# Graph attention scores: both blocks of every fourth lot summed on ScalarE, and one lot in four of left rows kept in DRAM in place of one in two

**Profiler page.** The page is one execution under the profiler, slowest core; times in us unless marked ns, Lnnn a source line. Parts: engine busy times, 40 slices in busy tenths (PEclk is TensorE's granted clock), DMA queues, the critical chain, the costliest instruction groups (busy, mean ns, idle before and its releaser), DMA issues. The chain is left out here.

```text
span 2400.0 us, 25874 instructions
## 1 busy us (share of the span) xinstructions
PE 1619.6 (67%) x6741; PEld 846.0 (35%) x6781; DVE 1670.9 (70%) x2945; ACT 747.4 (31%) x3438; POOL 1212.3 (51%) x1117
## 2 busy tenths in 40 slices
PE   6797899589332999938579876593049998116652
PEld 3343344344131566514234353241014443114431
DVE  7998962976964122225289999985879998747775
ACT  4137734421000111101067777664000000004542
POOL 0067777850067677734167667652025553046652
PEclk9898999589755999978799999897559999557885
DMA  4000000000051476530288888877028995138883
GB/s 149 0 2 2 2 2 1 2 6 1 0 211 54 158 246 222 156 88 3 91 288 283 271 272 276 265 230 160 0 107 300 309 312 180 45 106 303 312 296 135
DMA packets 139857, 350.60 MB, mean 146 GB/s; under 512 B 36015, under 2 KB 36271, under 8 KB 139338
## 3 DMA queue, kind: packets, MB, share of 16 engines
q0 software_dynamic: 69760, 178.12, 24.6%
q1 hardware_dynamic: 69978, 171.09, 20.6%
HBM read 290.84 MB, written 58.28 MB: 145 GB/s over the span
## 5 line engine op out<-in xcount | busy, mean ns | idle before, releaser
L600 POOL DMA_INDIRECT edge_low<-final_low,l_low_at x264 | 307.5, 1165 | 206.5 <-DVE l_low_at L889 126.4
L422 POOL DMA_INDIRECT edge_final<-final_low,final_at_i x264 | 270.2, 1023 | 261.4 <-PEq L262 134.6
L1495 POOL DMA_INDIRECT score_left<-gat_left,k_src_i x272 | 300.5, 1105 | 149.5 <-issue 57.1
L1615 ACT ACTIVATE score_spare<-score_prod 128x65 f32<-128x65 f32 x1088 | 262.6, 243 | 62.2 <-DVE score_prod L1659 61.8
L1598 PE MATMUL score_z<-gats_nxr,score_hot 128*128 x790 | 202.5, 396 | 106.0 <-DVE score_prod L1655 94.8
L1811 POOL DMA_INDIRECT agg_left<-gat_left,k_src_i x136 | 134.4, 988 | 237.3 <-ACTq L1794 138.7
L1844 PE MATMUL agg_acc<-agg_wx,agg_to 128*128 128x512 f32 x544 | 236.2, 597 | 0.0
L1615 ACT ACTIVATION_READ_ACCUMULATOR score_spare<-score_prod 128x1 f32 x1088 | 203.4, 187 | 0.0
L1655 DVE TENSOR_TENSOR score_prod<-score_left,score_z 128x1024 f32<-128x1024 f32 x136 | 165.3, 1216 | 41.9 <-DMA score_left<-gat_left,k_src_i 22.8
L1824 DVE TENSOR_TENSOR agg_wx<-agg_left,gat_alpha 128x1024 f32<-128x1024 f32 x136 | 165.9, 1220 | 6.6 <-DMA agg_left<-gat_left,k_src_i 6.6
L1659 DVE TENSOR_TENSOR score_prod<-score_prod,gats_att 128x1024 f32<-128x1024 f32 x136 | 165.4, 1216 | 0.0
(11 more groups left out here) (532 smaller groups left out, 3135.4 us busy)
## 6 DMA issues: line engine op xcount, KB each, us to landing
gat_kept<-score_left SPq DMA_DIRECT2D x68, 520.0 KB, 4.4
agg_left<-gat_kept SPq DMA_DIRECT2D x68, 520.0 KB, 4.2
moew_w<-in_L_ffn_W SPq DMA_DIRECT2D x16, 2048.0 KB
sig_w<-in_tile_table SPq DMA_DIRECT2D x8, 2048.0 KB
score_row<-edge_local SPq DMA_DIRECT2D x34, 256.0 KB, 5.1
tile_out<-tile_y SPq DMA_DIRECT2D x24, 256.0 KB, 5.6
score_left<-gat_left,k_src_i POOLq DMA_INDIRECT x272, 4.8
edge_low<-final_low,l_low_at POOLq DMA_INDIRECT x264, 2.1
```

The lines of the kernel that those rows point to most:

```text
L422: pool.indirect_dma_start(out=self.table, out_offset=bass.IndirectOffsetOnAxis(ap=self.at_i[:, c:c + 1], axis=0), in_=self.low[:, c, :], i ...
L600: pool.indirect_dma_start(out=low_t, out_offset=bass.IndirectOffsetOnAxis(ap=low_at[:, c:c + 1], axis=0), in_=low[:, c, :], in_offset=None ...
L1495: pool.indirect_dma_start(out=left[:, n % RING, u, :], out_offset=None, in_=table, in_offset=bass.IndirectOffsetOnAxis(ap=k.src_i[:, LOT * ...
L1615: i = act.activation(spare[:, h, :], prod[:, n % PRODS, 1, h, :], ACT.Copy, accum_out=alpha[:, out(n, 1)][:, h:h + 1])
```

**Starting point.**

| | before |
|---|---|
| median of 3 runs | 2404.07 us |
| profiled execution, its own time | 2401.69 us |
| its span in the trace | 2400.0 us |
| TensorE busy | 1619.6 us, 67% |
| VectorE busy | 1670.9 us, 70% |
| ScalarE busy | 747.4 us, 31% |
| GpSimd busy | 1212.3 us, 51% |
| scores: first gather to last accumulating activation | 1190.5 to 1652.9 us |
| sum: first gather to start of the last TensorE product | 1779.0 to 2029.4 us |

**Task.**

```python
x_l = (x @ W_l).reshape(n, H, C)
x_r = (x @ W_r).reshape(n, H, C)
m = jax.nn.leaky_relu(x_l[src] + x_r[dst], negative_slope=0.2)
alpha = jnp.einsum('ehc,hc->eh', m, att)
...                                   # softmax of alpha over the edges of one dst
out = jax.ops.segment_sum(w[:, :, None] * x_l[src], dst, num_segments=n)
```

**Change tried.** Two edits. In `gat_scores` every fourth lot (n % 4 == 2) has both its blocks summed by ScalarE, with sixteen activations in place of eight, and VectorE's `tensor_reduce` is left out for it; the scratch tile has a slot for each block. And the lots that are kept in DRAM are those with n % 4 == 3, 34 in place of 68; `gat_sum` gathers the other 102 with two indirect DMAs each, where it gathered 68.

```diff
+KEPT = 4
+
 def keeps(n):
-    return n % 2 == 1
+    return n % KEPT == KEPT - 1
+
+def whole(n):
+    return n % 4 == 2
+
+def halved(n):
+    return sum(not whole(i) for i in range(n))
...
-        spare = m.sb("spare", [P, H8, HE])
+        spare = m.sb("spare", [P, LOT, H8, HE])
...
-                        sp.dma_start(kept_t[n // 2, :, :], left[...]).then_inc(kept[n % RING], 16)
+                        sp.dma_start(kept_t[n // KEPT, :, :], left[...]).then_inc(kept[n % RING], 16)
...
-                    for h in range(H8):
-                        i = act.activation(spare[:, h, :], prod[:, n % PRODS, 1, h, :], ACT.Copy,
-                                           accum_out=alpha[:, out(n, 1)][:, h:h + 1])
+                    for u in range(0 if whole(n) else 1, LOT):
+                        for h in range(H8):
+                            i = act.activation(spare[:, u, h, :], prod[:, n % PRODS, u, h, :], ACT.Copy,
+                                               accum_out=alpha[:, out(n, u)][:, h:h + 1])
                     i.then_inc(second, 1)
...
                     if n >= PRODS:
-                        act.wait_ge(first, n - PRODS + 1)
+                        act.wait_ge(first, halved(n - PRODS + 1))
...
                 def total(n):
+                    if whole(n):
+                        return
                     dve.wait_ge(copied, n + 1)
                     dve.wait_ge(multd, n + 1)
                     dve.tensor_reduce(alpha[:, out(n, 0)], prod[:, n % PRODS, 0, :, :], AX.X, ALU.add).then_inc(first, 1)
...
-                        sp.dma_start(left[:, n % DEEP, :, :]..., kept_t[n // 2, :, :]).then_inc(got[n % DEEP], 16)
+                        sp.dma_start(left[:, n % DEEP, :, :]..., kept_t[n // KEPT, :, :]).then_inc(got[n % DEEP], 16)
...
-        kept_t = nc.dram_tensor("gat_kept", (LOTS // 2, P, LOT * XR), F32).ap()
+        kept_t = nc.dram_tensor("gat_kept", (LOTS // KEPT, P, LOT * XR), F32).ap()
```

More of the change, by code:

```diff
@@ L1562, in _ @@
                         sp.wait_ge(got[n % RING], 16 * LOT * (n // RING + 1))
-                        sp.dma_start(kept_t[n // 2, :, :], left[:, n % RING, :, :].rearrange("p u d -> p (u d)")).then_inc(kept[n % RING], 16)
+                        sp.dma_start(kept_t[n // KEPT, :, :], left[:, n % RING, :, :].rearrange("p u d -> p (u d)")).then_inc(kept[n % RING], 16)
                 for b in range(RING):
@@ L1801, in _ @@
                             sp.wait_ge(free, n - DEEP + 1)
-                        sp.dma_start(left[:, n % DEEP, :, :].rearrange("p u d -> p (u d)"), kept_t[n // 2, :, :]).then_inc(got[n % DEEP], 16)
+                        sp.dma_start(left[:, n % DEEP, :, :].rearrange("p u d -> p (u d)"), kept_t[n // KEPT, :, :]).then_inc(got[n % DEEP], 16)
             @block.gpsimd
```

**Outcome.** The kernel now needs 1.8% more time.

The changed kernel takes 2447.48 us (median of 4 runs, 2441.56 to 2449.76) where the kernel before took 2403.27 us (median now of 4 runs, 2400.82 to 2408.84): a ratio of 1.0179, 95% interval 1.0158 to 1.0200. It is 44 us slower.

The account below looks back on a forecast made before the run. VectorE was taken to bound the scores, and GpSimd, in place of TensorE, the sum after the change. The terms were 2404 - 18 (scores) + 14 (sum) = 2400 us, range 2387 to 2416.

Parts of the forecast that it names:

- the scores 18 us shorter: Scores stage: net gain of 18 us from dropped reductions and fewer stores, after what ScalarE gives back.
- the sum 14 us longer: Sum stage: GpSimd becomes the bound with 204 gathers; the stage ends near 2044 us instead of 2030, +14 us.
- 204 gathers at 1.25 to 1.29 us: Sum: GpSimd's gathers take 255 to 263 us from the first at 1779 us.
- The price of a gather: Sum: 0.988 us for each gather on GpSimd and about 0.3 us of issue after it.
- the 34 dropped reductions: Scores, VectorE: 34 of 136 block reductions of 0.687 us disappear, 23 us at most, perhaps 18 of this counting.
- TensorE's pace: Scores, towards the end: TensorE's mixing products set the pace, so perhaps 18 us of the 23 count.
- the fewer stores: Scores: half the stores of kept lots go, so VectorE's 19.4 us of waits for gathers shrink by about 5.
- forecast at 95 of 100 us: Scores: extra activations lift ScalarE from 76 to about 95 us of 100; its in-order queue gives back a few microseconds.
- the way to a slower kernel that I thought strongest: ScalarE cuts the scores' gain to 5 us, the sum loses 17, ending at 2416 us; slower overall had 0.27.

**Why the prediction was wrong.**

The forecast was 2400 us, within 2387 to 2416: the scores 18 us shorter, the sum 14 us longer. The kernel took 2447.48 us. The scores came in as forecast; the sum lost five times as much as forecast.

- **The main cause.** The sum became 69.2 us longer (250.4 to 319.6 us), and 49 to 55 us of this is one effect: a gather (an indirect DMA issued by GpSimd) is held up while VectorE executes an instruction whose two operands both lie in SBUF, here the multiplication of the left rows by alpha (1.22 us, once per lot). With that multiplication replaced by a copy on ScalarE, and all 204 gathers kept, the stage took 264.2 us, 55.4 us less, and the kernel 2392.9 us. With a useless two-operand instruction of 1.22 us put back on VectorE beside it, the stage took 312.9 us, 48.7 us more again, and the kernel 2441.2 us; with a one-operand instruction of the same 128x1024 tile and 1.21 us, 264.1 and 2396.3 us. The clash alone, 204 gathers at 1.225 us in place of 0.95, is 56 us. The Trainium skill, page "SBUF — State Buffer", section "Who interferes with whom", states that a VectorE instruction with two SBUF inputs contends with a GpSimd instruction that reads SBUF. With that rule the trace of the changed kernel agrees for these gathers, which take their indices from SBUF: 1.38 us in the mean beside the multiplication, 0.95 us beside an idle VectorE. The same section infers that `tensor_tensor` leaves the generation of DMA descriptors alone; for an indirect DMA the measurement decides: GpSimd's instruction took up to 2.00 us in place of 0.95.
- **The step that failed:** "204 gathers at 1.25 to 1.29 us", the term that gave the sum its +14 us. The price of a gather, 0.988 us and about 0.3 us of issue, was read from a stretch of the sum before the change, in which GpSimd waited 76.1 us for buffers. Each of those waits ended with the end of a multiplication, so the first gather that followed started in the gap behind it and took 0.95 us, and the second as a rule started in the tail of the next multiplication and lost about 0.06 us. Once GpSimd has more work than the lots' pace allows, it never waits, starts at any time, and meets the multiplication: 1.225 + 0.30 = 1.53 us, and 204 of them are 312 us where I had 255 to 263. The rest of the step was right. GpSimd became the bound (it waited 0.3 us for buffers, and TensorE was busy 39.66 of 50 us), and without the clash, with ScalarE copying the rows, the loss of the count alone is 264.2 - 250.4 = 13.8 us, forecast 14.
- **A hint that was there.** In the scores before, a gather had a mean of 1.107 us over 1205 to 1645 us. The gathers that started in the multiplication by `att`, two SBUF operands, took 1.30 us, those in the maximum with PSUM or in the reduction 0.95. Splitting the mean by what VectorE was doing would have shown that the price depends on it; even the plain mean gives 204 x (1.107 + 0.30) = 287 us, not 255 to 263.
- **The scores: right sum, wrong parts.** I credited the 34 dropped reductions with 23 us at most, less what TensorE's pace and ScalarE would hold back, and the fewer stores with about 5 us; net 18, measured 20.5; that the parts added up so well was in part luck. With the dropped reductions alone the kernel took 2404.6 us (ratio 1.0000) and the stage was 3.3 us shorter; with the halved stores alone the stage was 14.0 us shorter, and the dropped reductions on top of them made it 6.5 us shorter again. VectorE was not the only bound: with all stores in place part of the time that it saved went into waiting for gathers (25.9 us, it was 19.4). With the stores halved it ran 99.93 of 100 us in the middle of the stage even with all its reductions; a gather then landed in 4.2 us (median, 4.8 before) and GpSimd waited 9.4 us for stores to free a buffer (17.7 before); which of the two shortened the stage is not shown.
- **ScalarE** was forecast at 95 of 100 us, almost level with VectorE; it was at 91.85 us, and the way to a slower kernel that I thought strongest, ScalarE eating the gain of the scores down to 5 us while the sum loses 17, didn't happen. The kernel became slower through the sum alone, which lost 69 us.
- **Splitting the multiplication doesn't help.** As two instructions of 0.68 us, one per block, the kernel took 2447.0 us. Of the 54 gathers that started in a first half before the second began, 34 waited for that half alone and 19 for both, but 133 of 204 still started in one half or the other, and the mean gather was 1.189 us, as in another execution of the unsplit code (1.188 us).

What stays open: whether it is the reading of the indices that is held up. A gather that started 0.05 us after the multiplication waited for it, while gathers already under way when it started kept their 0.95 us; that fits a short read at the beginning, but no run here took the indices away. It is also open why the one-hot `tensor_scalar`, with one tile and one number per row as inputs, holds up a gather as well (27 gathers of one run, by at most 0.11 us), and why a gather got in between the halves of some pairs and not of others.

**What to carry to other kernels.**

The price of an instruction read from a stretch in which its engine waits can be that of a lucky phase: before moving work onto an engine so that it becomes the bound, split its durations by what the other engines were doing when it started, and price the case in which nothing keeps it in step with them. Where GpSimd gathers beside VectorE, look at how much time VectorE spends in instructions with two SBUF operands: here 1.22 us of each lot raised the mean gather from 0.95 us to between 1.19 and 1.23 us. And a stage in which one engine is busy 94% can still be held back by something else: in the scores the halved stores alone were worth 14 us and the dropped reductions alone 3 us, though here the halved stores had to be paid for with more gathers in the sum.

**What the runs showed of the hardware that I had not expected.**

- An indirect gather on GpSimd takes 0.95 us, but ends 0.82 us after the end of a VectorE instruction with two SBUF operands in which it starts, so it took up to 2.00 us beside one of 1.23 us.
- VectorE's multiplication is hardly slowed in return. It takes 1.22 us, also where it starts while a gather is under way; only where both started within 0.05 us of each other, and the gather kept its 0.95 us, did it take longer, at most 1.30 us (with the useless two-operand instruction).
- A `tensor_reduce` of 1.21 us with one SBUF operand holds no gather up (116 gathers, 0.95 us), nor does `tensor_tensor` with its other operand in PSUM (40 gathers, 0.95 us).
- The one-hot `tensor_scalar` does, for as long as it lasts (0.28 us): 27 gathers that started in one ended 0.82 us after its end and took up to 1.06 us. It is also held up itself: one that started about 0.5 us after a gather took up to 0.53 us.
- Two halves of 0.68 us back to back don't act on GpSimd like one instruction: 34 of 54 gathers that started in the first half ended 0.82 us after it, 19 waited for both.
